# Layer 2 experts: tokens grouped once by their pair of experts, in place of twice by expert, and no separate combining stage

**Profile.** The page is one execution under the profiler, slowest core; times in us unless marked ns, Lnnn a source line. Parts: engine busy times, 40 slices in busy tenths (PEclk is TensorE's granted clock), DMA queues, the critical chain, the costliest instruction groups (busy, mean ns, idle before and its releaser), DMA issues. The chain is left out here.

```text
span 1055.0 us, 25825 instructions
## 1 busy us (share of the span) xinstructions
PE 779.4 (74%) x7713; PEld 574.7 (54%) x7713; DVE 628.3 (60%) x2891; ACT 553.4 (52%) x1477; POOL 527.5 (50%) x538
## 2 busy tenths in 40 slices
PE   5898989889862999996288888888506988887000
PEld 2565555656541888885155555555405977776000
DVE  3787777878860212121258888887525867666087
ACT  3675756666641333332257777777304645544056
POOL 4454544545451355445002555555542777777442
PEclk9999999999965999999579999999657999999555
DMA  3664342524322244331402222211127887673196
GB/s 93 233 188 116 67 87 56 93 54 76 72 49 74 87 129 127 115 94 58 133 22 61 82 80 79 76 58 42 42 65 197 259 243 207 205 204 97 57 258 178
DMA packets 146139, 119.03 MB, mean 113 GB/s; under 512 B 22921, under 2 KB 122383, under 8 KB 146064
## 3 DMA queue, kind: packets, MB, share of 16 engines
q1 hardware_dynamic: 127824, 82.09, 30.5%
q0 software_dynamic: 15616, 34.67, 9.2%
q10 hardware_dynamic: 2624, 1.36, 0.5%
HBM read 68.61 MB, written 47.65 MB: 110 GB/s over the span
## 5 line engine op out<-in xcount | busy, mean ns | idle before, releaser
L787 POOL DMA_INDIRECT scratch_xs<-c_x,c_place x128 | 123.9, 968 | 156.6 <-DVE c_x L1128 121.9
L1225 POOL DMA_INDIRECT scratch_told<-d_ys,d_dest x144 | 140.0, 972 | 70.6 <-issue 32.9
L522 POOL TENSOR_TENSOR a_prob<-a_prob,a_rinv 128x512 f32<-128x512 f32 x64 | 66.9, 1046 | 131.6 <-DVE a_rinv L486 128.5
L612 POOL DMA_INDIRECT scratch_moe<-b_ys,b_token x80 | 77.7, 972 | 99.7 <-DVE b_ys L684 76.7
L659 ACT ACTIVATE b_hT<-b_ps_h 128x320 f32<-128x320 f32 x128 | 55.9, 437 | 98.0 <-PE b_ps_h L637 87.0
L1252 PE MATMUL d_ps_h<-d_xsT,d_w 128*128 128x256 f32 x288 | 79.7, 400 | 17.0 <-DVE d_xsT L1337 15.9
L1283 ACT ACTIVATE d_ys<-d_xs,d_is_first 128x128 f32<-128x128 f32 x144 | 49.7, 393 | 66.5 <-DVE d_is_first L1343 66.5
L1260 PEld LDWEIGHTS d_ps_y<-d_w,d_hT 128*128 128x128 f32 x576 | 75.6, 192 | 3.6
L647 PE MATMUL b_ps_y<-b_w,b_hT 128*128 128x128 f32 x640 | 75.6, 278 | 0.7 <-issue 0.6
L1260 PE MATMUL d_ps_y<-d_w,d_hT 128*128 128x128 f32 x576 | 75.8, 275 | 0.0
L542 POOL DMA_INDIRECT scratch_slots<-a_y,a_slot x64 | 63.2, 988 | 24.7 <-issue 15.1
(11 more groups left out here) (217 smaller groups left out, 1989.8 us busy)
## 6 DMA issues: line engine op xcount, KB each, us to landing
d_w<-in_w SPq DMA_DIRECT2D x72, 256.0 KB
d_xs<-scratch_xs SPq DMA_DIRECT2D x72, 132.0 KB, 2.5
b_w<-in_w SPq DMA_DIRECT2D x32, 256.0 KB
e_told<-scratch_told SPq DMA_DIRECT2D x32, 256.0 KB, 3.7
scratch_slots<-a_zeros POOLq DMA_DIRECT2D x8, 645.0 KB, 4.6
b_xs<-scratch_slots SPq DMA_DIRECT2D x16, 322.5 KB, 3.3
a_xT<-in_xT SPq DMA_DIRECT2D x16, 256.0 KB
a_kexp<-a_kT SPq DMA_DIRECT2D x128, 32.0 KB
```

The source lines that it names most:

```text
L522: nc.gpsimd.tensor_tensor(e, e, rinv[t][:, :].rearrange("p (h a) -> p h a", a=1) .to_broadcast([P, H0, WIN]), ALU.mult).then_inc(sem["a_no ...
L612: pool.indirect_dma_start(dram["moe"], bass.IndirectOffsetOnAxis(token[par][:, t:t + 1], 0), ys[par][:, t, :], None, bounds_check=NT * P - ...
L787: pool.indirect_dma_start(dram["xs1"], bass.IndirectOffsetOnAxis(place[q][:, k, u:u + 1], 0), x3[q][:, u, :], None).then_inc(sem[f"c_scatt ...
L1225: pool.indirect_dma_start(dram["told"], bass.IndirectOffsetOnAxis(dest[q][:, t:t + 1], 0), ys[q][:, t, :], None, bounds_check=2 * NT * P - ...
```

**Old kernel.**

| quantity | value |
|---|---|
| time, median of 3 | 1045.92 us (1043.99 to 1047.12) |
| span of the profiled execution | 1055.0 us |
| TensorE matmul busy | 779.4 us (74%) |
| TensorE weight load busy | 574.7 us (54%) |
| VectorE busy | 628.3 us (60%) |
| ScalarE busy | 553.4 us (52%) |
| GpSimd busy | 527.5 us (50%) |
| moved by DMA | 119.03 MB, mean 113 GB/s |

**Task.**

```
gate_scores = sigmoid(xf @ gate_w.T + balance_bias)          # [8192, 8]
topk_scores, topk_idx = top_k(gate_scores, 2)
topk_scores = topk_scores / (topk_scores.sum(-1) + 1e-6)
comb = zeros(8192, 8).at[rows, topk_idx].add(topk_scores)
h   = silu(einsum('td,ehd->teh', xf, w1))
out = einsum('te,ted->td', comb, einsum('teh,edh->ted', h, w2))
x   = layernorm(x + out)
```

**Modification.** Each token belongs to one of the 28 unordered pairs of experts. `phase_attention1` now ranks a token within its pair and scatters its row once, with the token number and the shares of the lower and the higher expert. While it runs, it also has the DMA queues copy the weights of the 8 experts into a table in DRAM by pair, 512 KB an entry, 28 entries. `phase_pairs` takes the place of `phase_experts1` and `phase_combine1`. It works on `PAIR_TILES` = 91 tiles of 128 tokens (8192 tokens and up to 127 unused rows for each of 28 pairs); a tile loads its rows and one 512 KB entry of the table, runs both experts, adds both results and the residual on VectorE, and normalises there (statistics on VectorE in groups of 8 tiles, the application on GpSimd). The finished rows are scattered straight into the output. The loops are written out in full, with no hardware loop.

The diff, cut to its core; lines removed from `phase_experts1` and `phase_combine1`, which go altogether, are left out (they stand in the kernel above):

```diff
+PAIRS = [(a, b) for a in range(E1) for b in range(a + 1, E1)]
+NPAIR = len(PAIRS)
+LISTS = 2 * NPAIR
+ROWP = C + 3
+FIRST_PAIR = [PAIRS.index((a, a + 1)) for a in range(E1 - 1)]
+PAIR_BLOCKS = NT + 1
+SPARE_BLOCK = NPAIR * PAIR_BLOCKS
+PAIR_TILES = (NT * P + NPAIR * (P - 1)) // P
+FULL_TILES = -(-(NT * P - NPAIR * (P - 1)) // P)
...
+        w12, w12_pairs = dram["w12_1"], dram["w12_pairs"]
 
         def body(it, s):
             t, par = s % TPS, (s // TPS) % 2
             b = 2 * it + par
-            if isinstance(it, int) and it == 0:
-                sp.dma_start(spare[E1 * REGION1 + s], zeros[:, :].rearrange("p (t c) -> p t c", t=2)).then_inc(sem["c_spare"], 16)
+            if isinstance(it, int) and it == 0 and s == 0:
+                sp.dma_start(dram["paired"][SPARE_BLOCK * P:(SPARE_BLOCK + 1) * P, :], zeros[:, :]).then_inc(sem["c_spare"], 16)
+            if isinstance(it, int) and it == 1 and s < E1 - 1:
+                n, at0 = E1 - 1 - s, E1 * s + s + 1
+                sp.dma_start(w12_pairs[at0:at0 + n, :, 0, :], w12[s:s + 1].to_broadcast([n, P, 2 * F1])).then_inc(sem["c_w12_pairs"], 16)
+                sp.dma_start(w12_pairs[at0:at0 + n, :, 1, :], w12[s + 1:E1]).then_inc(sem["c_w12_pairs"], 16)
             if t == 0 and lagged(it, s, -8) and not (isinstance(it, int) and it == -1):
                 sp.wait_ge(sem["c_res1"], TPS * (b + 1))
                 load(b + 2, par)
         rows_of(sp, body)
-        sp.wait_ge(sem["c_spare"], 16 * SPARE1)
+        sp.wait_ge(sem["c_spare"], 16)
+        sp.wait_ge(sem["c_w12_pairs"], 32 * (E1 - 1))
...
-                for k in range(2):
-                    for u in range(TPS):
-                        pool.indirect_dma_start(dram["xs1"], bass.IndirectOffsetOnAxis(place[q][:, k, u:u + 1], 0),
-                                                x3[q][:, u, :], None).then_inc(sem[f"c_scatter_out{q}"], 16)
+                for u in range(TPS):
+                    pool.indirect_dma_start(dram["paired"], bass.IndirectOffsetOnAxis(place[q][:, u:u + 1], 0),
+                                            x3[q][:, u, :], None).then_inc(sem[f"c_scatter_out{q}"], 16)
...
-                out = p_g[:, 64:64 + TPS * E1]
+                out = p_g[:, 64:64 + TPS * NPAIR]
...
-                nc.vector.tensor_tensor(hot2[:, :, :], rev[:, :, :], spread(who[:, 1, :]), ALU.is_equal).then_inc(sem["c_hot2"], 1)
-                dve.wait_ge(sem["c_hot2"], b - 1)
+                nc.vector.tensor_tensor(upper[:, :], who[:, 0, :], who[:, 1, :], ALU.max).then_inc(sem["c_pair"], 1)
+                nc.vector.tensor_tensor(lower[:, :], who[:, 0, :], who[:, 1, :], ALU.min).then_inc(sem["c_pair"], 1)
+                dve.wait_ge(sem["c_pair"], 2 * (b - 1))
+                nc.vector.scalar_tensor_tensor(code[:, :], upper[:, :], float(E1), lower[:, :], ALU.mult, ALU.add)\
+                    .then_inc(sem["c_code"], 1)
+                nc.vector.tensor_tensor(low_first[:, :], who[:, 0, :], who[:, 1, :], ALU.is_gt).then_inc(sem["c_order"], 1)
+                dve.wait_ge(sem["c_code"], b - 1)
                 wait(dve, sem["c_rank_ps"], b - 2)
-                nc.vector.tensor_tensor(hot[:, :, :], hot1[:, :, :], hot2[:, :, :], ALU.add).then_inc(sem["c_hot"], 1)
+                nc.vector.tensor_tensor(hot[:, :, :], pair_code[:, :, :],
+                                        code[:, :].rearrange("p (t a) -> p t a", a=1).to_broadcast([P, TPS, NPAIR]),
+                                        ALU.is_equal).then_inc(sem["c_hot"], 1)
+                dve.wait_ge(sem["c_order"], b - 1)
+                nc.vector.tensor_tensor(held[:, :], low_first[:, :], top[:, 0, :], ALU.mult).then_inc(sem["c_held"], 1)
+                nc.vector.scalar_tensor_tensor(high_first[:, :], low_first[:, :], 0.0, top[:, 0, :], ALU.is_equal, ALU.mult)\
+                    .then_inc(sem["c_held"], 1)
+                dve.wait_ge(sem["c_held"], 2 * (b - 1))
+                nc.vector.tensor_tensor(share[:, 0, :], held[:, :], top[:, 1, :], ALU.max)
+                nc.vector.tensor_tensor(share[:, 1, :], high_first[:, :], top[:, 1, :], ALU.max).then_inc(sem["c_share"], 1)
             if gate3:
                 bb, q = b - 2, par
                 dve.wait_ge(sem["c_rank_ps"], bb + 1)
-                nc.vector.tensor_tensor(at[:, :, :], p_g[:, 64:64 + TPS * E1].rearrange("p (t e) -> p t e", t=TPS),
-                                        base[:, :, :], ALU.add).then_inc(sem["c_at"], 1)
+                nc.vector.tensor_tensor(at[:, :, :], p_g[:, 64:64 + TPS * NPAIR].rearrange("p (t e) -> p t e", t=TPS),
+                                        pair_row[:, :, :], ALU.add).then_inc(sem["c_at"], 1)
                 nc.vector.tensor_reduce(batch_n[:, :], hot[:, :, :].rearrange("p t e -> p e t"), AX, ALU.add)\
                     .then_inc(sem["c_batch_n"], 1)
                 nc.vector.scalar_tensor_tensor(total[:, 0, :], top[:, 0, :], 1e-6, top[:, 1, :], ALU.add, ALU.add)\
                     .then_inc(sem["c_total"], 1)
                 dve.wait_ge(sem["c_at"], bb + 1)
-                nc.vector.tensor_tensor(at1[:, :, :], at[:, :, :], hot1[:, :, :], ALU.mult).then_inc(sem["c_at1"], 1)
-                nc.vector.tensor_tensor(at2[:, :, :], at[:, :, :], hot2[:, :, :], ALU.mult).then_inc(sem["c_at2"], 1)
+                nc.vector.tensor_tensor(at_mine[:, :, :], at[:, :, :], hot[:, :, :], ALU.mult).then_inc(sem["c_at_mine"], 1)
                 dve.wait_ge(sem["c_batch_n"], bb + 1)
                 nc.vector.tensor_tensor(seen[:, :], seen[:, :], batch_n[:, :], ALU.add).then_inc(sem["c_seen"], 1)
                 dve.wait_ge(sem["c_total"], bb + 1)
                 nc.vector.reciprocal(total[:, 1, :], total[:, 0, :]).then_inc(sem["c_rtotal"], 1)
                 if not isinstance(it, int) or bb >= 2:
 
-                    dve.wait_ge(sem[f"c_scatter_out{q}"], 128 * (it - 1))
+                    dve.wait_ge(sem[f"c_scatter_out{q}"], 64 * (it - 1))
                     nc.vector.tensor_scalar(x3[q][:, :, C], x3[q][:, :, C], float(2 * SEQ), None, ALU.add)
-                nc.vector.tensor_copy(x3[q][:, :, C + 1], who[:, 0, :])
                 with nc.allow_low_precision(reason="sums of one whole number and zeros, in float32 inside"):
-                    dve.wait_ge(sem["c_at1"], bb + 1)
-                    nc.vector.tensor_reduce(place[q][:, 0, :], at1[:, :, :], AX, ALU.add)
-                    dve.wait_ge(sem["c_at2"], bb + 1)
-                    nc.vector.tensor_reduce(place[q][:, 1, :], at2[:, :, :], AX, ALU.add)
+                    dve.wait_ge(sem["c_at_mine"], bb + 1)
+                    nc.vector.tensor_reduce(place[q][:, :], at_mine[:, :, :], AX, ALU.add)
                 dve.wait_ge(sem["c_rtotal"], bb + 1)
+                dve.wait_ge(sem["c_share"], bb + 1)
                 for k in range(2):
-                    last = nc.vector.tensor_tensor(x3[q][:, :, C + 2 + k], top[:, k, :], total[:, 1, :], ALU.mult)
+                    last = nc.vector.tensor_tensor(x3[q][:, :, C + 1 + k], share[:, k, :], total[:, 1, :], ALU.mult)
...
+    N, IN, LATE, G, FC = PAIR_TILES, 8, 32, 8, F1 // P
+    LEAD, ROUNDS = 32, 6
...
+    def due(g, i):
+
+        first = min(G * g + G, N)
+        return min(first + 1 + i // 3, N)
...
         sp.wait_ge(sem["d_table"], 1)
+        for n in range(N):
+            q = n % IN
+            if n >= IN:
+                sp.wait_ge(sem["d_res"], n - IN + 1)
+                sp.wait_ge(sem["d_dest"], n - IN + 1)
+                sp.wait_ge(sem["d_y_ps"], n - IN + 1)
+            if n == FULL_TILES:
+                sp.wait_ge(sem["d_tails_out"], 16 * NPAIR)
+            at = sp.value_load(tile_code[0:1, n:n + 1], min_val=0, max_val=CODE_MAX)
+            sp.dma_start(xs[q][:, :], block_rows[at >> 6]).then_inc(sem[f"d_xs_in{q}"], 16)
+            sp.dma_start(w12[q][:, :, :], dram["w12_pairs"][at & 63]).then_inc(sem[f"d_w_in{q}"], 16)
 
     @block.gpsimd
     def _(pool):
+        def normalise(m):
+            g, j, q = m // G, m % G, m % LATE
+            scalars = ln[g % (LATE // G)]
+            pool.wait_ge(sem["d_shift"], g + 1)
+            if m >= LATE:
+                pool.wait_ge(sem[f"d_out{q}"], 16 * (m // LATE))
+            nc.gpsimd.tensor_scalar(y[q][:, :], res[q][:, :], scalars[:, 1, j:j + 1], scalars[:, 4, j:j + 1],
+                                    ALU.mult, ALU.add).then_inc(sem["d_y_sb"], 1)
+
+        pool.wait_ge(sem["d_tails"], 1)
+        for p in range(NPAIR):
+            row = pool.value_load(tails[0:1, p:p + 1], min_val=p * PAIR_BLOCKS * P, max_val=p * PAIR_BLOCKS * P + NT * P)
+            pool.dma_start(dram["paired"][bass.ds(row, P), :], zeros[:, :]).then_inc(sem["d_tails_out"], 16)
+        normalise(0)
+        for m in range(N):
+            if m + 1 < N:
+                normalise(m + 1)
+            pool.wait_ge(sem["d_y_sb"], m + 1)
+            pool.wait_ge(sem["d_dest"], m + 1)
```

(140 more changed lines are left out.)

311 lines of the change are left out of this document (72 added, 239 removed).

**After the run.** The kernel now needs 1.6% less time.

The changed kernel takes 1030.08 us (median of 4, 1028.57 to 1032.5), the kernel before 1046.52 us in the same comparison: ratio 0.9838, 95% interval 0.9813 to 0.9864, or 16.4 us less. The profiled executions differ by more, 1055.0 against 1030.9 us, as that of the kernel before is itself some 8 us above its median. Later comparisons ran on other chips, on which the kernel before took 1050.8 to 1070.4 us, so between them only ratios and stretches of a trace are compared.

The account below looks back on a forecast made before the run. The prediction took the new loop as bound by TensorE and DMA alike, about 2.25 us a tile each. Its terms, +42 - 56 + 10 + 3 - 9 = -10 us, taken a little lower, gave 1034 us, range 1008 to 1062.

Parts of the forecast that it names:

- The end: After the last matmul: combining goes, about -80 us; GpSimd's trailing tiles, last statistics and DMA add some 24; net -56 us.
- The plan ahead of the loop: Between attention and the tile loop: a shorter plan of the tiles saves 2 us.
- The expert loop: Loop over 91 tiles: 2.35 us a tile, 214 us against about 172 before, so +42 us.
- The second bound: DMA in the tile loop: a full share gives 290 GB/s, so about 2.25 us a tile.
- The rival: Tile loop bound by DMA at 252 GB/s: 2.6 us a tile, 237 us, kernel about 1057 us; chance of slower 0.30.
- Attention: Attention phase: +10 us of VectorE work and +3 us of table copying, less 7 us of scatters at its end.
- The wider gating work: VectorE in attention: four more small operations and five wider ones, about 1 us a sequence, of which 10 us count.
- The halved scatters: End of the attention phase: half the scatters save 7 us.
- The copies: Attention phase: copying 14.7 MB into the table, DMA share 0.26 but same queue as the sequence loads, +3 us.

**Why the sum came out nearly right, with two of its terms wrong.**

The forecast was 1034 us; the kernel takes 1030.08 us, 16.4 us less than before (ratio 0.9838). The direction and the main source of the gain were right. The main cause of the outcome is that the combining stage is gone while the expert loop hardly grew: from the last matmul to the end the kernel needs 34.2 us in place of 82.9, and the loop 178.7 us in place of 171.2. Against that stands a stall in attention that the weight copies cause, 18 us. That the sum (-10 us, taken as -12) came close is in part luck: the loop was forecast 34.5 us too dear, and the other terms together 20.5 us too cheap. The measured terms below come from the two profiled executions and add up to -24.1 us, as that of the kernel before was some 8 us slower than its median; which of them holds these 8 us is open. The terms one by one:

**The end (forecast -56 us, measured -48.7).** The combining stage was forecast to give back 80 us, and GpSimd's normalising and scattering behind the last matmul to cost 24. Right in kind. GpSimd needs 23.7 us from the last matmul to the end of its last scatter, but its parts are others: fourteen tiles left at 1.67 us each, and not eleven at 1.6 us and 6 us besides. The forecast also went 2 us lower as GpSimd might trail by less than eleven tiles; it trails by more. From its last scatter to the end of the execution another 10.5 us pass in which no engine works. Less the 2.9 us by which the old ending was longer than 80 us, that is what was missed.

**The plan ahead of the loop (forecast -2 us, measured -0.2).** A shorter plan of the tiles was to save 2 us; from the last scatter of attention to the second tile's transpose it takes 20.2 us, in place of 20.4.

**The expert loop (forecast 2.35 us a tile and +42 us, measured 1.96 us and +7.5).** The loop was forecast with two limits, TensorE and DMA, both at 2.25 us a tile, and a little over both. This is the term that was missed most, and the step that failed is how rows were read. Eight weight-load records shown as 1.08 us were taken for 0.135 us each. They follow each other at 0.111 us; the rest is the length of the last record, over which the next group is already under way. In the chain of waits of the changed kernel eight records cost 0.89 us, and a tile 0.89 + 0.89 + 0.11 = 1.89 us.

The second bound, 290 GB/s for a full DMA share, was no bound either: 354 GB/s passed. It was scaled from a loop whose transfers were 132 KB of rows in 528-byte pieces and scatters of 512-byte pieces beside 256 KB of weights. Here 512 of 642 KB are weights in larger pieces, which is the likely reason; no run shows it by itself. A run that loaded weights for eight tiles only brought the DMA share from 0.99 to 0.25 and left the loop at 178.7 us: TensorE sets the pace, not DMA.

**The rival (loop bound at 252 GB/s and 2.6 us a tile, about 1057 us).** It didn't occur here. One step away its pace does, for another reason. With each tile's weights loaded by two DMAs of 256 KB in place of one of 512 KB, the loop takes 2.44 us a tile from the table (222 us) and 2.60 us straight from the original weights (237 us, and the kernel 1.7% slower than before, with no copies and no stall). One DMA in 2 KB pieces is as fast as one in 4 KB pieces (179.7 us), so the size of the pieces is not the reason. SyncE is: it needs 1.73 to 1.80 us to read a tile's code and issue two DMAs, and 2.3 to 2.5 us for three, and with three it waited for buffers only 1.1 us in 120. With the third issued by ScalarE the loop takes 180.5 us, 1.98 us a tile, and the kernel 0.9653 of the time before, against 0.9641 with one DMA and the copies spread likewise. That run moved the third DMA to another queue as well, so against a limit of the queue there are only SyncE's turns, as long with the queue still short. What the table by pair buys is one issue a tile on a sequencer that has none to spare, some 44 to 58 us of loop. The forecast gave it no value at all beyond its bytes.

That fits what the Trainium skill says in "DMA: Bandwidth & Descriptors" (Rules for kernel authors): spreading DMAs over several issuing engines gives no bandwidth and only saves sequencer issue time. Issue time was what lacked here, by the 2.41 us of a SyncE turn against a tile of 2.44. Its "Perfetto Trace Analysis" (What "DMA-bound" means) names the issuing sequencer as one of the limits, seen by a track solid with DMA slices. Here the slices fill 1.2 of 2.35 us of a turn and SyncE is the limit all the same; the measurement decides, and the start-to-start time is what to read.

**Attention (forecast +13 us less 7 at its end, so +6; measured +17.4).** The wider gating work was forecast at 10 us; between two loads of a sequence there are 13.96 us before and 14.31 after, 5.6 us for sixteen. The halved scatters were forecast to save 7 us at the end of the phase, and give that back: it ends with sixteen scatters in a row before, 20.2 us, and with four after, 4.7 us. With the copies spread out, one behind each load of a sequence, the phase takes 272.0 us, against 271.7 before. The copies were forecast at 3 us, the term that was mis-sized here. The forecast named what was to happen, that they stand in the same queue as the loads, but had no row for its size beside a DMA share of 0.26. A share says how much room there is, not who stands in line. SyncE issues the copies and the loads in one program; issued in a row, a single copy held it up to 10.55 us, a load went out 16 us late, and VectorE waited 15.8 us for it. The same copies added alone to the kernel before cost 24 us (ratio 1.0229); spread out they cost nothing that shows, and the changed kernel falls to 0.9641 of the time before.

Half of the copies were slow by themselves, those that repeat one expert's weights over seven entries down to one. Alone in the queue they moved 170 GB/s for seven entries, 139 for six, 103 for four and 51 for two, at DMA shares of 0.46, 0.37, 0.26 and 0.13. The Trainium skill, "DMA: Bandwidth & Descriptors" (Rules for kernel authors), says that an outermost dimension of fewer than 16, as in a leading broadcast, confines a DMA to at most that many engines. The trace agrees: 7, 6, 4 and 2 of 16 are 0.44, 0.38, 0.25 and 0.13. The other half of the copies also have seven entries or fewer in front as the kernel writes them, but there the rows of all entries lie at one even distance, and the one of seven entries moved 353 GB/s at a share of 0.96. That they are taken as one long run of rows is a likely reading and no more. No run wrote the broadcast with the partitions in front.

**What to carry to other kernels.**

Take the pace of pipelined instructions from start to start or from the chain of waits, never from the busy time of a short group, which holds the tail of its last record once too often. When a loop's transfers change, count the issues of the engine that issues them as a resource of their own, with its register work: here one more DMA a tile cost 0.5 to 0.6 us of SyncE a turn and 44 us of loop, while DMA had room. And a bulk copy in idle DMA time is free only if no load stands behind it in the same program: put it out in pieces behind the loads.

**What the runs showed of the hardware.**

- A turn of SyncE that reads a tile's code from a table took about 1.73 us with two DMAs whose address comes from it and about 2.3 us with three of 128 partitions (2.60 us where two of them had 64 partitions), though one issue shows as only 0.33 us.
- DMA moved 330 to 354 GB/s from 820 to 980 us at a share of 0.97 to 1.00, and the loop was as long (178.7 us) as with the share at 0.25: no loss to matmuls at a granted clock of 0.95 to 1.00.
- A DRAM to DRAM copy that repeats one 256 KB block over n entries moved 23 to 26 GB/s for each entry (170 GB/s for seven, 51 for two).
- Two weight DMAs of 64 partitions each gave a DMA share of 1.03 at 242 GB/s, two of 128 partitions 0.85 at 261 GB/s; the share alone doesn't tell what a queue could move.
